# A graph-attention and graph-convolution kernel: stack semaphores per head, a rebuilt entry, and the convolution's first step prepared in the last attention batch

## The chip, the cores and the metric

The kernel runs on 1 core of one Trainium2 chip. The metric is the device time of one execution in microseconds (us), lower is better. The chip's five engines are named as the profile names them: PE (TensorE matmuls; PEld is its weight load), DVE (VectorE), ACT (ScalarE), POOL (GpSimd) and SP (SyncE, which here issues nearly all DMAs).

## The reference

Input x has 16 batches of 512 rows and 384 columns, and adj holds a 512x512 matrix for each. Two layers follow, each behind a layer norm with relu and each with a residual:

```python
h = maximum(layernorm(x), 0)
q, k, v = split_heads(h @ Wq + bq), ...        # 12 heads of 32
scores = q @ k.T / sqrt(32) + beta * adj       # masked where adj is 0
x = x + softmax(scores) @ v
h = maximum(layernorm(x), 0)
for l in range(2):                             # the convolution
    a = softmax(h @ h.T / sqrt(384)) * adj
    attn = a / (a.sum(-1) + 1e-10)
    ctx = (attn * upper) @ (h @ wl.T + bl) + diag(attn) * (h @ ws.T + bs) + (attn * lower) @ (h @ wr.T + br)
    h = relu(layernorm(ctx) * g + beta)
out = x + h
```

## The kernel before

The program has two phases, `attention_phase` and `convolution_phase`. Each is one block with a program for every engine; all engines meet in a barrier at the end of a block. Rows are cut into R=4 tiles of 128, columns into C=3 chunks of 128. Products that need full precision are made of three matmuls of float32r parts (hi x lo, lo x hi, hi x hi; `TERMS`), and so weights and features are held as `_hi` and `_lo`, the rest after rounding.

**Attention.** `walk` runs batch 0, a loop of seven pairs of batches, batch 15 (the last) and a tail. A batch is 48 *units*: unit n is head group t = n // 16, row tile r and head 4t + n % 4. The body of each engine is one loop over *steps* n = 0..47, and tables of numbers say which other work is put into which step (`QK_STEPS`, `V_STEPS`, `HT_STEPS`, `OUT_STEPS`, ...). In a step PE makes the scores of unit n (L369, into one of two banks), transposes the exponentials of unit n-3 (L380) and, every eighth step, multiplies two groups with v (L396). DVE adds the mask and takes the minimum (L616), ACT takes the exponential (L502), and ACT or, for 12 units of `DVE_UNITS`, DVE moves the transposed block out (L495, L625). The projections for head groups 1 and 2 stand in steps 0 to 14 of the batch itself, those of group 0 and of v for the next batch in steps 19 to 46, as do the next batch's norm and the transposes of h.

**The stack.** The operands of a scores matmul are four stacked parts of q and k. They come from `a_qk_src` by DMA: `stack_group` has 4 heads x 4 pieces, 16 DMAs of 128 KB, all issued by SP. One semaphore per group t counts them (`stack_in[t]`), and PE waits for all 16 at the group's first unit, steps 0, 16 and 32. SP works through one queue: load of x, stack of group 1, stores of x1 (the attention layer's result, in DRAM), loads of x_res and adj, stack of group 2, stack of group 0 of the next batch.

**The entry.** Before `walk` there is a prologue: x, three weight matrices, small constants, adj and x_res are loaded; batch 0 is normalised; its h is transposed (L332, 12 transposes), made relu and split by ACT and DVE; ACT and DVE split the weights; PE projects q, k (L338) and v (L345); ACT and DVE move q and k; SP stacks group 0. POOL turns adj into the mask `neg_adj` (L303, L307, L310, each over the whole 128x2048).

**The end of attention.** The tail transposes the last context blocks back through one bank (`OUT_BANK`, L420), DVE scales (L585), POOL adds the residual (L319), SP stores x1 and waits until the stores have landed. In the last batch SP also loads the first convolution layer's weights and x1 of batch 0 ahead of stack group 2.

**Convolution.** Batches go in pairs, each with four steps s (layer x batch). A step makes u = h h^T (L966, with transposes L971), copies, negates and exponentiates it, multiplies it with adj (L1178), makes 12 products of h with the weights (L979, biases added by DVE in L1200), transposes the weights of the mix (L996), mixes (L1012) and norms. Before its `walk` the block makes the identity and the masks on POOL, transposes nine chunks of the first layer's weights (L938), splits them (L1046 on ACT, L1124 on DVE), norms batch 0 (L1131 to L1147), transposes its h (L952) and splits that. The second layer's nine chunks are transposed between the first step's products (`CHUNK_AFTER`). DVE and ACT wait for all constants ahead of `walk`.

## Time and profile before

| | us |
|---|---|
| median of 3 runs (lowest, highest) | 2426.15 (2425.77, 2426.6) |
| the profiled execution, its own time | 2425.03 |
| its span, first to last instruction | 2423.3 |
| attention, up to the barrier at its end | 1150.9 |
| convolution, from there | 1272.4 |

The span is what the trace shows; 1.7 us of the profiled execution lie around it, and the median of the runs is 1.1 us above that execution. PE is busy for 97% of the span, so a wait of PE is the thing to look for: time that PE sits idle, or runs at half of its clock, is time of the kernel. The clock that the chip granted PE is in the page's second part and in the windows (1.00 is 2.4 GHz, 0.50 is 1.2 GHz). A timeline row gives the start, the time from start to end, the engine, line and tiles, how many instructions it merges, and in brackets the idle time before it with what ended it. Matmuls overlap their neighbours, so their pace is the distance of their starts.

### The profile page before, as it was taken

The page shows a single profiled execution, that of the slowest core. Times are in us where ns is not written, and L with a number is a line of the kernel's source. Part 1 is how long each engine was busy: PE and PEld are TensorE (multiplying, and loading weights), DVE is VectorE, ACT ScalarE, POOL GpSimd, SP SyncE. Part 2 cuts the span into 40 slices and gives each one's busy share as a digit, 9 for nine tenths or more (in the row PEclk, how much of TensorE's full clock was granted, in tenths as well). Part 3 has the DMA queues.
Part 4 walks back from the last instruction along what each step waited for, and adds up shares of the span by engine and source line. Part 5 has one row for each costly group of instructions (what it writes and reads, how often), then busy time and mean ns, then how long its engine had stood idle before and what let it go on. Part 6 is the DMA issues. An engine that isn't in the chain of part 4 may idle for free.

```text
span 2423.3 us, 59812 instructions
## 1 busy us (share of the span) xinstructions
PE 2343.9 (97%) x19446; PEld 2153.1 (89%) x19446; DVE 1833.5 (76%) x4567; ACT 1397.3 (58%) x3174; POOL 924.0 (38%) x957
## 2 busy tenths in 40 slices
PE   6999999999999999997999999999999999999998
PEld 5888888888888888885899999999999999999998
DVE  4777777777777777775768778788687786977867
ACT  3888888888888888886333343333333333333232
POOL 2223332133233331220344545454454545454544
PEclk8999999999999999998999999999999999999999
...
DMA packets 123598, 207.14 MB, mean 85 GB/s; under 512 B 18416, under 2 KB 63984, under 8 KB 123376
## 3 DMA queue, kind: packets, MB, share of 16 engines
...
q14 instruction: 95, 0.78, 0.1%
...
## 4 chain that ended last, share of the span: by engine, by line
PE 45%; DVE 3%; issue 3%; POOL 1%; ACT 0%; DVEq 0%; POOLq 0%; ACTq 0%
PE b_ps_rows L979 22%; PE b_ps_mixed L1012 11%; PE b_ps_u L966 8%; PE b_ps_t L996 2%; PE b_ps_t L952 1%; DVE b_z L1147 1%; PE b_ps_u L971 1%; POOL b_at_diag L882 1%; DVE b_h_lo L1153 1%; DVE b_bn_m L1225 0%; DVE b_mixed L1218 0%; POOL b_rows L896 0%; POOL b_rstd_x L860 0%; DVE b_at L1205 0%; ACT b_at L1090 0%
## 5 line engine op out<-in xcount | busy, mean ns | idle before, releaser
L502 ACT ACTIVATE a_probs<-a_probs,a_neg_max 128x512 f32<-128x512 f32 x768 | 555.0, 724 | 79.8 <-DVE a_neg_max L616 76.9
L380 PE MATMUL a_ps_probs_t<-a_ident,a_probs 128*128 128x128 f32 x3072 | 463.2, 273 | 4.7 <-ACT a_probs_t L495 3.9
L380 PEld LDWEIGHTS a_ps_probs_t<-a_ident,a_probs 128*128 128x128 f32 x3072 | 379.1, 141 | 80.3 <-ACT a_probs L502 6.8
L896 POOL TENSOR_TENSOR b_rows<-b_full,b_rows 128x384 fp32r<-128x384 f32 x256 | 278.4, 1087 | 351.8 <-ACT b_rows L1083 351.7
L979 PE MATMUL b_ps_rows<-b_w_hi,b_h_lo 128*128 128x384 f32 x1152 | 401.6, 349 | 0.0
L495 ACT ACTIVATE a_probs_t<-a_ps_probs_t 128x512 f32<-128x512 f32 x576 | 342.9, 595 | 87.9 <-PE a_ps_probs_t L380 85.4
L979 PE MATMUL b_ps_rows<-b_w_hi,b_h_hi 128*128 128x384 f32 x1152 | 387.6, 336 | 0.0
L979 PE MATMUL b_ps_rows<-b_w_lo,b_h_hi 128*128 128x384 f32 x1152 | 387.5, 336 | 0.0
L369 PE MATMUL a_ps_scores<-a_stack 128*128 128x512 f32 x768 | 341.0, 444 | 33.5 <-DMA a_stack<-a_qk_src 29.1
L616 DVE CUSTOM_DVE_ANT_0 a_probs<-a_ps_scores,a_neg_adj_odd 128x512 f32<-128x512 f32 x384 | 260.0, 685 | 104.6 <-PE a_ps_scores L369 97.8
L616 DVE CUSTOM_DVE_ANT_0 a_probs<-a_ps_scores,neg_adj_or_x 128x512 f32<-128x512 f32 x384 | 259.7, 684 | 90.7 <-PE a_ps_scores L369 88.2
L1083 ACT ACTIVATE b_rows<-b_full 128x384 fp32r<-128x384 f32 x256 | 134.2, 524 | 322.5 <-DVE b_full L1200 320.7
L319 POOL TENSOR_TENSOR a_x<-a_x,a_x_res 128x384 f32<-128x384 f32 x64 | 65.3, 1020 | 557.3 <-DVE a_x L585 557.3
L1012 PE MATMUL b_ps_mixed<-b_rows,b_at 128*128 128x384 f32 x1152 | 227.1, 340 | 0.2 <-DVE b_w_lo L1124 0.2
L979 PEld LDWEIGHTS b_ps_rows<-b_w_lo,b_h_hi 128*128 128x128 f32 x1152 | 217.1, 188 | 0.0
L979 PEld LDWEIGHTS b_ps_rows<-b_w_hi,b_h_lo 128*128 128x128 f32 x1152 | 216.7, 188 | 0.4 <-DVE b_full L1200 0.4
L979 PEld LDWEIGHTS b_ps_rows<-b_w_hi,b_h_hi 128*128 128x128 f32 x1152 | 216.4, 188 | 0.0
L369 PEld LDWEIGHTS a_ps_scores<-a_stack 128*128 128x128 f32 x768 | 145.5, 190 | 68.4 <-DVE a_neg_max L616 29.1
L889 POOL TENSOR_TENSOR b_rstd_m<-b_var_m,b_minus_half 128x1 f32<-128x1 f32 x128 | 99.3, 775 | 268.8 <-DVE b_var_m L1234 268.8
L1012 PEld LDWEIGHTS b_ps_mixed<-b_rows,b_at 128*128 128x128 f32 x1152 | 199.5, 188 | 0.5 <-DVE b_w_lo L1124 0.5
L882 POOL TENSOR_TENSOR b_at_diag<-b_at,b_masks 128x256 fp32r<-128x256 f32 x256 | 189.8, 762 | 9.6 <-DVE b_at L1205 8.2
L1200 DVE TENSOR_TENSOR b_full<-b_ps_rows,b_bias 128x384 f32<-128x384 f32 x256 | 141.8, 554 | 66.5 <-PE b_ps_rows L979 66.1
...
## 6 DMA issues: line engine op xcount, KB each, us to landing
...
x_dram<-a_x SPq DMA_DIRECT2D x64, 192.0 KB, 2.0
out_dram<-z_or_y SPq DMA_DIRECT2D x64, 192.0 KB, 2.3
...
```

What stands on the lines that cost most here:

```text
L369: nc.tensor.matmul(ps_scores[n % 2][:, :], stack[:, h, 0, cols(r)], stack[:, h, 1, :], start=True, stop=True).then_inc(scores_mm, 1)
L380: last = nc.tensor.transpose(ps_probs_t[u % 2][:, cols(k)], probs[:, u % 4, cols(k)], ident[:, :])
L495: act.activation(probs_t[:, u % RING, :, :], ps_probs_t[u % 2][:, :].rearrange("p (k q) -> p k q", k=R), ACT.Copy).then_inc(pt_by_act, 1)
L502: act.activation(probs[:, n % 4, :], probs[:, n % 4, :], ACT.Exp, scale=-1.0, bias=neg_max[:, n:n + 1], accum_out=row_sum[:, par, r, h:h + ...
L616: nc.vector.tensor_tensor_reduce(out=probs[:, n % 4, :], in0=ps_scores[n % 2][:, :], in1=neg_adj[par][:, r], scale=1.0, scalar=3.0e38, op0 ...
L882: last = pool.tensor_tensor(at_diag[:, r, side, :, :], at[:, r, :, r, :].bitcast(F32), masks[:, side, :].unsqueeze(1).to_broadcast([P, 2, ...
L896: pool.tensor_tensor(rows[:, m, 1, r, :], full[:, k % 4, :], rows[:, m, 0, r, :].bitcast(F32), ALU.subtract).then_inc(rows_lo, 1)
L966: last = nc.tensor.matmul(ps_u[r % 2][:, first:N], h_part[a][:, c, cols(r)], h_part[b][:, c, first:N], start=(c == 0 and n == 0), stop=(c ...
L979: last = nc.tensor.matmul(ps_rows[k % 2][:, 0:D], h_part[a][:, c, cols(r)], w_part[b][:, l, m, c, :], start=(c == 0 and n == 0), stop=(c = ...
L1012: last = nc.tensor.matmul(ps_mixed[r % 2][:, 0:D], weights[:, a, :], rows[:, side, b, k, :], start=(j == 0 and n == 0), stop=(j == len(blo ...
L1083: act.activation(rows[:, m, 0, r, :], full[:, k % 4, :], ACT.Copy).then_inc(rows_hi, 1)
L1200: nc.vector.tensor_tensor(to, ps_rows[k % 2][:, 0:D], bias[:, l, m, :], ALU.add).then_inc(full_ready, 1)
```

## The change

1. **A stack semaphore per head.** `stack_in[t]` becomes `stack_in[t][j]`; PE waits for the four DMAs of one head at the first unit of that head (steps 0, 1, 2, 3, 16, ...). ACT, which must not overwrite `a_qk_src` before it is read, waits for all four.
2. **The entry.** The weights are loaded into `a_probs_t`, which leaves the mask tile free. PE runs 36 matmuls of the identity with itself ahead of the transposes of h and 12 behind them (`WARM_UP`). ACT splits the weights before relu instead of after. DVE splits Wq before h, and scales the constants last. POOL makes the mask row tile by row tile, and DVE waits for one row tile at a time (`neg_first`). x of batch 1 is loaded before the stack. The first stack is issued by two engines: heads 0 and 2 by SP, heads 1 and 3 by ACT.
3. **The last batch prepares the convolution.** In batch 15, steps that held the next batch's work now hold x1 of batch 0 (loaded at the start of that batch, before stack group 1, together with the weights), its norm, nine chunks of first-layer weights (transposed by PE, split by DVE alone), the transposes of h and their split. POOL makes the masks at the entry. Identity, masks, h and the first layer's weight tiles are shared by both phases.
4. **The tail and the seam.** The last context transposes go to banks 2, 0, 1, 2, and only the fourth waits for a scale; DVE adds the residual of row tiles 1 and 3, POOL that of 0 and 2. x1 shares its tile with `mixed`, and the scores banks become the banks of u: PE makes the first two blocks of u before the barrier. The wait for the stores moves to SP's queue in the convolution, behind the load of adj and of the first layer's biases. DVE waits for those biases (`bias_in`) ahead of `walk`, and DVE and ACT for the other constants at step s=1.

The diff, cut to its core:

```diff
-            for ch in range(C):
-                relu_h(0, ch)
-            for m in range(3):
-                act.wait_ge(weights_in[m], 16)
-                act.activation(w_hi[:, m], w_raw[m], ACT.Copy, scale=W_SCALE[m]).then_inc(w_hi_ready, 1)
+            for m in range(3):
+                weights_hi(m)
+            for ch in range(C):
+                relu_h(0, ch)
             act.wait_ge(consts_ready, 2)
             for m in range(2):
                 move_qk(0, 0, 0, m, False)
+            stack_first_heads(act, (1, 3))
             walk(act, body)
...
-                        if r == 0 and h % HG == 0:
-                            pe.wait_ge(stack_in[t], b * 16 * DMAS_PER_GROUP + 16 * DMAS_PER_GROUP)
+                        if r == 0:
+                            pe.wait_ge(stack_in[t][h % HG], b * PER_HEAD + PER_HEAD)
...
             pe.wait_ge(ident_ready, 2)
+            for n in range(WARM_UP[0]):
+                nc.tensor.matmul(ps_scores[n % 2][:, 0:P], ident[:, :], ident[:, :], start=True, stop=True)
             pe.wait_ge(z_ready, R)
...
+        NEXT_STATS_STEPS, NEXT_AGGR_STEPS = [3, 7, 9, 15], [10, 14, 15, 15]
+        CHUNK_STEPS = [16, 17, 18, 20, 21, 23, 25, 26, 27]
+        NEXT_Z_STEPS, NEXT_HT_STEPS = [20, 27, 27, 30], [31, 32, 34]
...
+                if cur and not nxt:
+                    sp.wait_ge(ht_mm, NB * C)
+                    sp.wait_ge(neg_ready, NB)
+                    sp.wait_ge(shifted, b * UN)
+                    for r in range(R):
+                        sp.dma_start(next_x[:, r, 0:D], x1_v[0][:, r]).then_inc(hand_over.x1_loaded, 16)
+                    for w, tile in zip(next_matrices, next_raw):
+                        sp.dma_start(tile, ...).then_inc(hand_over.weights_in, 16)
...
+                        if n - 2 in CHUNK_STEPS:
+                            chunk_lo(CHUNK_STEPS.index(n - 2))
+                        if n - 1 in CHUNK_STEPS:
+                            chunk_hi(CHUNK_STEPS.index(n - 1))
...
             walk(pe, body)
+            pe.wait_ge(h_hi_ready, NB * C + C)
+            pe.wait_ge(h_lo_ready, NB * C + C)
+            pe.wait_ge(shifted, NB * UN)
+            similarity_block(nc, hand_over, 0, (h_hi, h_lo), C, U_FIRST_BLOCK[0] * P, N).then_inc(hand_over.u_mm, 1)
+            similarity_block(nc, hand_over, 1, (h_hi, h_lo), C, U_FIRST_BLOCK[1] * P, N)
...
             load_adj(0, 0)
+            for m, v in enumerate((bl, br, bs)):
+                sp.dma_start(bias[:, 0, m, :], v[0].partition_broadcast(P)).then_inc(bias_in, 16)
+            sp.wait_ge(hand_over.x1_free, hand_over.x1_stored)
...
-            for r in range(R):
-                stats_of_x(0, 0, r)
-            moments_of_x(0, 0)
-            for n in range(SECOND):
-                ...
-            dve.wait_ge(consts_in, 16 * (3 * L + 4))
+            dve.wait_ge(bias_in, 16 * 3)
             walk(dve, pair)
```

Where it moves instructions, the engines' queues read as follows; a row is line, instruction, written and read tiles, and the size. ACT's queue in the entry, from its first instruction, before:

```order
L464 ACT_TABLE_LOAD
L464 ACTIVATE a_h_hi<-a_ps_mm 128x512 x3
L518 ACTIVATE a_w_hi<-neg_adj_or_x 128x1152
L518 ACTIVATE a_w_hi<-a_neg_adj_odd 128x1152
L518 ACTIVATE a_w_hi<-a_x 128x1152
L475 ACTIVATE a_qk_src<-a_ps_mm,a_bias_qk 128x512 x2
```

and after:

```order
L631 ACT_TABLE_LOAD
L631 ACTIVATE w_hi<-a_probs_t 128x1152 x3
L575 ACTIVATE h_hi<-a_ps_mm 128x512 x3
L587 ACTIVATE a_qk_src<-a_ps_mm,a_bias_qk 128x512 x2
L240 DMA a_stack<-a_qk_src 32x2x512 x2
L240 DMA a_stack<-a_qk_src 32x1024
L240 DMA a_stack<-a_qk_src 32x2x512 x3
L240 DMA a_stack<-a_qk_src 32x1024
L240 DMA a_stack<-a_qk_src 32x2x512
```

The weights now stand ahead of relu, and ACT issues eight stack DMAs ahead of its first exponential.

DVE's queue in the last batch from step 15 on, before. The first row is the last split of q and k; a unit of the mask is two rows, the second of which reads the minimum:

```order
L556 SCALAR_TENSOR_TENSOR a_qk_src<-a_ps_mm,a_bias_qk,a_qk_src 128x512
L616 ISA a_probs,a_neg_max<-a_ps_scores,a_neg_adj_odd 128x512
L616 ISA a_neg_max 128x1
L616 ISA a_probs,a_neg_max<-a_ps_scores,a_neg_adj_odd 128x512
L616 ISA a_neg_max 128x1
```

and after, from step 17 on, where the units are L779:

```order
L682 CAST w_hi<-a_ps_mm 128x384
L779 ISA a_probs,a_neg_max<-ps_scores_or_u,a_neg_adj_odd 128x512
L779 ISA a_neg_max 128x1
L688 TENSOR_TENSOR w_lo<-a_ps_mm,w_hi 128x384
L682 CAST w_hi<-a_ps_mm 128x384
L779 ISA a_probs,a_neg_max<-ps_scores_or_u,a_neg_adj_odd 128x512
L779 ISA a_neg_max 128x1
L688 TENSOR_TENSOR w_lo<-a_ps_mm,w_hi 128x384
```

Nine such pairs of a cast and a subtraction stand between the units of steps 17 to 29.

PE's queue at the seam, before, from the last context transposes to u (L74 ends the one block, L923 starts the other, and the barrier lies between):

```order
L420 MATMUL a_ps_mm<-a_ident,a_ctx_t 128x128 x12
L74 UNCONDITIONAL_BRANCH
L923 UNCONDITIONAL_BRANCH
L938 MATMUL b_ps_rows<-b_ident,z_or_y 128x128 x6
L938 MATMUL b_ps_u<-b_ident,z_or_y 128x128 x3
L938 MATMUL b_ps_u<-b_ident,adj_or_delta 128x128 x3
L938 MATMUL b_ps_rows<-b_ident,adj_or_delta 128x128 x6
L938 MATMUL b_ps_u<-b_ident,x_or_own 128x128 x6
L938 MATMUL b_ps_rows<-b_ident,x_or_own 128x128 x3
L952 MATMUL b_ps_t<-b_ident,b_z 128x128 x12
L966 MATMUL b_ps_u<-b_h_hi,b_h_lo 128x512
```

and after, from the last three of u's first 18 matmuls, which stand right behind the context transposes:

```order
L39 MATMUL ps_scores_or_u<-h_hi,h_lo 128x384
L39 MATMUL ps_scores_or_u<-h_lo,h_hi 128x384
L39 MATMUL ps_scores_or_u<-h_hi 128x384
L100 UNCONDITIONAL_BRANCH
L1075 UNCONDITIONAL_BRANCH
L1114 MATMUL ps_scores_or_u<-ident,b_u 128x128
L39 MATMUL ps_scores_or_u<-h_hi,h_lo 128x256
```

Twenty-seven transposes of weights and twelve of h have left the place between the barrier and u, and 18 of u's matmuls stand ahead of the barrier.

## Rows read from the trace of the kernel before

**Rows 1.** The page, part 1: busy time, share of the span, instructions.
```profile
PE 2343.9 (97%) x19446; PEld 2153.1 (89%) x19446; DVE 1833.5 (76%) x4567; ACT 1397.3 (58%) x3174; POOL 924.0 (38%) x957
```
**Rows 2.** Windows: stretch, length, busy by engine, granted clock, DMA share, GB/s.
```profile
32.00:34.00 2.00, 0.00 (x0) 0.00 (x0) 0.00 (x0) 0.00 (x0) 2.00 (x1) 0.62 0.98 217
200.64:1022.30 821.66, 807.42 (x8856) 690.24 (x8856) 637.70 (x1657) 713.85 (x1730) 228.34 (x108) 1.00 0.58 144
1135.40:1146.13 10.73, 6.14 (x90) 4.30 (x90) 3.67 (x9) 4.89 (x12) 1.99 (x2) 0.96 0.04 16
```
**Rows 3.** Waits, whole span: who waited for whom, us in total, times, longest.
```profile
PE a_ps_scores L369 <- DMA a_stack<-a_qk_src: 29.1, 17, 7.7
...
PEld a_ps_scores L369 <- issue: 11.5, 50, 1.8
```
**Rows 4.** Timeline of the entry: start, length, engine, line, tiles, idle before.
```profile
9.67 1.65 DVE L542 TENSOR_SCALAR z_or_y<-x_or_own,a_mean_var,a_rstd 128x384 f32<-128x384 f32 x4 [1.61 <-POOL a_rstd L292]
14.02 1.87 DVE L548 SCALAR_TENSOR_TENSOR a_h_lo<-a_ps_mm,a_h_hi 128x512 fp32r<-128x512 f32 x3
15.98 1.36 DVE L642 SCALAR_TENSOR_TENSOR a_w_lo<-neg_adj_or_x,a_w_hi 128x1152 fp32r<-128x1152 f32 x1
17.48 0.77 PE L338 MATMUL a_ps_mm<-a_h_hi,a_w_lo 128*128 128x512 f32 x1 [3.22 <-DVE a_w_lo L642]
22.51 0.39 PE L338 MATMUL a_ps_mm<-a_h_hi,a_w_lo 128*128 128x512 f32 x1
22.74 0.40 PE L338 MATMUL a_ps_mm<-a_h_lo,a_w_hi 128*128 128x512 f32 x1
24.11 0.69 ACT L475 ACTIVATE a_qk_src<-a_ps_mm,a_bias_qk 128x512 fp32r<-128x512 f32 x1 [1.66 <-PE a_ps_mm L338]
24.83 0.75 DVE L556 SCALAR_TENSOR_TENSOR a_qk_src<-a_ps_mm,a_bias_qk,a_qk_src 128x512 fp32r<-128x512 f32 x1 [1.50 <-ACT a_qk_src L475]
25.68 10.38 SPq L221 DMA_DIRECT2D a_stack<-a_qk_src  x16
38.02 0.79 PE L369 MATMUL a_ps_scores<-a_stack 128*128 128x512 f32 x1 [7.70 <-DMA a_stack<-a_qk_src]
43.01 0.79 PE L369 MATMUL a_ps_scores<-a_stack 128*128 128x512 f32 x1 [1.22 <-DVE a_neg_max L616]
```
**Rows 5.** Timeline of PE: step 16 of batch 0, step 32 of the last batch.
```profile
64.72 0.50 PE L369 MATMUL a_ps_scores<-a_stack 128*128 128x512 f32 x1 [1.89 <-DMA a_stack<-a_qk_src]
...
1116.71 0.79 PE L369 MATMUL a_ps_scores<-a_stack 128*128 128x512 f32 x1 [4.29 <-DMA a_stack<-a_qk_src]
```
**Rows 6.** Timeline of the last batch: PE behind ACT, and the issue of group 2.
```profile
1098.00 16.91 SPq L221 DMA_DIRECT2D a_stack<-a_qk_src  x16
...
1102.81 0.63 PE L380 MATMUL a_ps_probs_t<-a_ident,a_probs 128*128 128x128 f32 x4 [0.33 <-ACT a_probs_t L495]
1103.99 0.63 PE L380 MATMUL a_ps_probs_t<-a_ident,a_probs 128*128 128x128 f32 x4 [0.33 <-ACT a_probs_t L495]
```
**Rows 7.** Timeline of the tail and the seam.
```profile
1142.47 0.55 PE L420 MATMUL a_ps_mm<-a_ident,a_ctx_t 128*128 128x128 f32 x3 [0.72 <-ACT a_ctx_t L512]
1146.13 0.90 PE L420 MATMUL a_ps_mm<-a_ident,a_ctx_t 128*128 128x128 f32 x3 [0.65 <-DVE a_x L585]
1152.55 0.78 SPq L822 DMA_DIRECT2D b_bias<-in_L_gnn_bs_dram  x1
1158.57 1.01 DVE L1124 TENSOR_TENSOR b_w_lo<-b_ps_u,b_w_hi 128x384 fp32r<-128x384 f32 x2
1168.04 0.69 DVE L1169 TENSOR_SCALAR_CACHE_REDUCE adj_or_delta<-b_u 128x512 f32<-128x512 f32 x1 [5.33 <-ACT b_u L1067]
1172.18 0.42 PE L979 MATMUL b_ps_rows<-b_w_hi,b_h_lo 128*128 128x384 f32 x1
1174.02 0.56 DVE L1200 TENSOR_TENSOR b_full<-b_ps_rows,b_bias 128x384 f32<-128x384 f32 x1 [0.28 <-PE b_ps_rows L979]
```
**Rows 8.** The page, part 6: DMA issues, KB each, us to landing.
```profile
b_bias<-in_L_gnn_bs_dram SPq DMA_DIRECT2D x2, 192.0 KB, 6.1
```

367 lines of the change are left out of this document (230 added, 137 removed).

## The prediction

> **What bounds the kernel now.** I read the page's first part, then the windows by stage, then what PE waited for, then the timelines of the places where PE was idle or slow. PE is busy for 97% of the span [rows 1], and in the steady attention batches for 807.42 of 821.66 us at full clock [rows 2]. The convolution is denser still and the change leaves its loop alone. So a gain has to come out of PE's idle and half-clock time, and this lies in four places: the entry, one wait a batch at step 16, the last batch, and the seam between the phases. Elsewhere other engines' work costs nothing as long as it stays under PE's.
>
> **The waits for the stack.** PE waited 29.1 us, in 17 pieces, for the stack's DMAs [rows 3]. Single rows give 7.70 at the entry [rows 4], 1.89 at step 16 of batch 0 and 4.29 at step 32 of the last batch [rows 5]. 29.1 - 7.7 - 1.9 - 4.3 leaves 15.2 us in 14 pieces of about 1.1, one at step 16 of nearly every batch. There a whole group was needed while its 16th DMA was landing. The first head's four DMAs land twelve issues earlier, at 0.65 us each (10.38 for 16, rows 4), or 7.8 us, and each later head is needed a step later. So no per-head wait can take the old one's place. What is late next is ACT: right behind step 16 it has no idle time while PE has light steps, and it is busy for 713.85 of 821.66 us over all [rows 2]. Bounds: all 15.2 us come back, or, where ACT was nearly late already, 5 us. I take 60%, **-9 us**. The added waits (nine a batch on PE, nine on ACT) ride on instructions that wait anyway.
>
> **The entry.** Step 2's scores started at 43.01 us [rows 4]; I work that row out anew.
> DVE ends z at 11.3. Wq's split (1.36) follows at once since ACT has split the weights while it had nothing else, then the three h_lo (1.87): 14.6 instead of 17.48 for PE's first projection [rows 4]. The 18 projections of q and k took until 23.9, or 6.4 us, most of them at half clock; two of the last, at full clock, start 0.23 apart (22.51, 22.74). If the warm-up matmuls keep the clock all 18 take 4.1, to 18.7. DVE still has two weight splits (2.7) and the constants ahead of the first q move, to 17.6, so that move (0.69 + 0.75) ends by 19.1 and the second, behind PE, at 20.5. Cold, it is 22.3. I take 20.9 for the start of the stack, against 25.68: -4.8.
> The stack itself took 10.38 us to issue and 2 more to land. In the middle of that time the DMA engines were busy for 0.98 [rows 2], so a second issuing engine has nearly nothing to add: heads 2 and 3 land at 20.9 + 12.3 = 33.2. By those rows the two issuers share the same rate. The Trainium skill says the same ("DMA: Bandwidth & Descriptors", section "Issuing engines are not separate DMA queues"): issuing on two engines saves sequencer time alone. By that page the stack's 12.3 us stay; if issuing were what limits, they would be 7.2.
> Step 2 needs head 2: 33.2 instead of 43.01, or -9.8, since x of batch 1, for which DVE held unit 0 back, is there long before, and POOL's row tile 0 takes a quarter of its 13.6 us. ACT is through its eight issues by about 31, ahead of step 3's need. With the 1.89 us at step 16 and 1 us of cold matmuls, the entry gives **-12.7**. Bounds: -10 (clock lost, ACT held by its own issues) and -18 (the stack at twice the pace).
>
> **The last batch.** The 4.29 us wait goes, and with it some 4.4 us at half clock behind it, worth about 1. Against that stands DVE's new work in steps 17 to 35: 18 operations of 128x384 at 0.48 (two took 1.01, [rows 7]) are 8.6 us, four norms 1.9, three h splits 2.0. From step 16 to 31 DVE would have 16 units of 0.69, three copies of 0.65 and most of that: about 23.5 us. Before, these 16 steps took 18.6, ACT's pace (PE behind ACT, 1.18 a unit from 1102.81 to 1103.99, rows 6). So DVE sets the pace there and the batch loses 5 us, which the wait and the clock give back. PE's 39 transposes lie in the time it waits for DVE. DVE also waits up to 2 us at step 3 for x1, issued by SP only at the batch's start; PE's context burst of 1.9 us covers it. Stack group 2, which took 16.91 us to issue beside the weights' loads [rows 6], now stands alone and is early. Sum **0**, bounds -4 (PE and DVE interleave well) and +6 (each DVE queue entry adds to PE's wait).
>
> **The seam.** I follow PE's third product of the first convolution step, which started at 1172.18 + 2 x 1.57 = 1175.3 (the first product of nine matmuls ends 0.28 ahead of DVE's 1174.02, so 384 columns pass in 0.17; rows 7). The first context transposes start at 1142.47 [rows 7]; with four banks the rest follow in 1.8 us instead of 4.6, to 1144.2. The 18 matmuls of u (nine of 512 columns, nine of 384) take 9 x 0.23 + 9 x 0.17 = 3.6, to 1147.8. DVE's and POOL's adds and SP's store issues end within that time, and the landing of the stores is waited for no longer. The barrier then opens at 1148.3 instead of 1150.9. PE's rest of u and two products last until 1155. But DVE is held ahead of its loop by the first layer's biases, behind 1 MB of adj in SP's queue: before, the third was issued 1.6 us behind the barrier and took 6.1 to land [rows 8], so 1148.3 + 7.7 = 1156. From DVE's first negation to the first bias add ended 6.5 us before (1168.04 to 1174.58), part of it waiting for PE; six operations of 0.69 and the add are 4.9. I take 5.3: the third product starts at 1161.3, -14.0. PE then sat idle for 6 us and works at half clock at first, as it did behind the 4.29 us wait: +2.2. The rest of the step is as before. **-11.8**, bounds -7 and -16.
> What speaks against it: the Trainium skill ("TensorE: Matmul & The Clock Gate", Part 4) holds that transposes do not count as activity for the clock. Between 1135.40 and 1146.13 PE had little but transposes and was granted 0.96 [rows 2], so the row leans the other way, but the last three transposes took 0.90 against 0.55 [rows 7].
>
> **Sum.** -9 - 12.7 + 0 - 11.8 = -33.5 us against the profiled execution's 2425.03 (span 2423.3): 2391.5, and with the 1.1 us by which the median lies above it, **2392.6**.
>
> **The rivals.**
> - *Everything comes back* (0.18). Waits for the stack give 15.2, the entry 17, the seam 14: -46, **2380**. For it speaks how full PE is in the steady batches [rows 2], with nothing else near it; against it the DMA share and the bias wait.
> - *The seam runs cold* (0.10). If transposes keep no clock, u's 18 matmuls take 6.7 us instead of 3.6, and the barrier and the biases move with them: +3.1, **2395.7**. It lies beside my forecast, but shows in the granted clock.
> - *DVE and ACT take the gain* (0.17). DVE paces the last batch (+6), ACT keeps two thirds of the waits (-5), the entry is cold (-10) and the seam gives 7: -16, **2410**. For it speaks ACT's pace of 1.18 us a unit in the last batch [rows 6].
> - *The added waits cost PE* (0.05). Nine more waits a batch, 144 in all, at the scores matmul. If each broke the pull-ahead of weight loads, PE would stand for the issue. Rows 3 have 11.5 us in 50 such gaps, 0.23 each, up to 1.8. At 0.23 the 144 cost 33 us and the gain is gone; above it the kernel is slower, at 0.3 us each it is 43 us more than my forecast, **2436**. Against it: the other 39 scores matmuls of a batch wait as well and show no gap.
>
> **How the numbers follow.** My forecast has 0.50, from 2385 to 2401. The range must hold 0.8: it leaves out half of the first rival, the last one and part of the third, 2379 to 2409. It takes in the bounds of each term but not all of them on one side. A difference under 0.2%, 4.9 us, is about what a measurement of this kernel can't tell from none. Faster has 0.93, the same 0.03, slower 0.04.
>
> **What would show it.** Right: no wait of the scores matmul for a stack DMA at steps 16 and 32; step 2's scores near 33 us; DVE without idle time in steps 17 to 29 of the last batch; the barrier near 1148 less what came before it, and DVE's first operation of the convolution 7 to 8 us behind it, with PE idle ahead of the third product. Wrong: a new wait of PE for exponentials behind step 16 as long as the old one, warm-up matmuls that end so early that the clock is at 0.50 again when z is ready, or a last batch longer by more than 6 us.

## The result, and the profile after

| us | before | after |
|---|---|---|
| median, both kernels on one chip | 2426.38 | 2409.36 |
| lowest and highest (4 runs each) | 2425.77, 2430.09 | 2407.88, 2411.21 |
| the profiled execution | 2425.03 | 2410.11 |
| its span | 2423.3 | 2408.3 |

The ratio is 0.9929, with a 95% interval of 0.9916 to 0.9942: 17 us faster. The prediction said 2392.6, with a range up to 2409.0; the measured median lies 0.4 us above its end, and the gain is half of the 33.5 us that the sum gave. The direction was right. Four terms of the sum came out lower than forecast, and the largest miss is that of the waits for the stack, which has the wrong sign.

The page's first part and the waits of PE over the whole span (who waited for whom: us in total, times, longest), to be held against [rows 1] and [rows 3]:

```profile
PE 2347.4 (97%) x19542; PEld 2158.3 (90%) x19542; DVE 1837.9 (76%) x4578; ACT 1393.7 (58%) x3165; POOL 926.0 (38%) x961
```

```profile
PE a_ps_mm L409 <- DVE a_qk_src L695: 14.8, 14, 1.1
PE b_ps_rows L1122 <- DVE b_full L1337: 8.2, 6, 5.5
PE ps_scores_or_u L459 <- DMA a_stack<-a_qk_src: 4.6, 2, 2.4
```

The 29.1 us of DMA waits have shrunk to 4.6, all of it at the entry. But a new wait has come, and it has the size and the number of the steady part of the old one: 14 times 1.06 us, PE ahead of the transposes of h (L409) for DVE's last split of q and k (L695). Before, that wait took 0.24 us in one batch.

I set the two traces side by side at the starts of seven instructions of PE (timelines of PE; the last row is the span):

| at the start of | before | after | gained since the row above |
|---|---|---|---|
| transposes of h, batch 0 | 65.49 | 55.71 | 9.8 |
| transposes of h, batch 14 | 1023.08 | 1016.08 | -2.8 |
| step 16 of the last batch | 1092.88 | 1086.02 | -0.1 |
| scores of step 47, last batch | 1134.95 | 1126.61 | 1.5 |
| third product of the convolution | 1175.38 | 1156.08 | 11.0 |
| first mixing matmul | 1196.12 | 1178.65 | -1.8 |
| end | 2423.3 | 2408.3 | -2.5 |

So 9.8 at the entry (forecast 12.7), minus 2.8 in fourteen steady batches (forecast plus 9), 1.3 in the last batch (forecast 0), 9.1 in the seam (forecast 11.8), and 2.5 lost in a convolution loop that the change leaves alone (forecast 0). Together that is 15.0 but for rounding, the spans' difference.

The timeline of the entry (start, length, engine, line, tiles, idle before), against [rows 4]:

```profile
1.59 10.39 PE L547 MATMUL ps_scores_or_u<-ident 128*128 128x128 f32 x72 [1.59 <-POOL ident L328]
11.82 1.47 PE L409 MATMUL a_ps_mm<-ident,z_or_y 128*128 128x128 f32 x12
13.09 1.89 DVE L674 SCALAR_TENSOR_TENSOR h_lo<-a_ps_mm,h_hi 128x512 fp32r<-128x512 f32 x3 [0.47 <-ACT h_hi L575]
13.13 2.84 PE L552 MATMUL ps_scores_or_u<-ident 128*128 128x128 f32 x24
15.73 0.48 PE L415 MATMUL a_ps_mm<-h_hi,w_lo 128*128 128x512 f32 x1
21.69 8.49 SPq L240 DMA_DIRECT2D a_stack<-a_qk_src  x8
21.70 8.64 ACTq L240 DMA_DIRECT2D a_stack<-a_qk_src  x8
28.74 0.50 PE L459 MATMUL ps_scores_or_u<-a_stack 128*128 128x512 f32 x1 [2.37 <-DMA a_stack<-a_qk_src]
33.82 0.79 PE L459 MATMUL ps_scores_or_u<-a_stack 128*128 128x512 f32 x1 [2.25 <-DMA a_stack<-a_qk_src]
```

The projections start at 15.73, not at 14.6: DVE's h_lo ended at 14.98, but the second warm-up held PE until about 15.7 (its last pass starts at 15.70). The stack is issued at 21.69 (forecast 20.9) and the scores of step 2 start at 33.82 (forecast 33.2, before 43.01).

The timeline of the seam, against [rows 7]:

```profile
1134.14 1.74 PE L513 MATMUL a_ps_mm<-ident,a_ctx_t 128*128 128x128 f32 x12 [0.72 <-ACT a_ctx_t L626]
1139.22 0.34 PE L39 MATMUL ps_scores_or_u<-h_hi 128*128 128x384 f32 x1
1142.42 0.40 SPq L967 DMA_DIRECT2D b_adj_even<-in_adj_dram  x1
1143.89 1.84 SPq L984 DMA_DIRECT2D b_bias<-in_L_gnn_bs_dram  x1
1151.44 0.69 DVE L1306 TENSOR_SCALAR_CACHE_REDUCE adj_or_delta<-b_u 128x512 f32<-128x512 f32 x1 [12.66 <-DMA b_bias<-in_L_gnn_bs_dram]
1156.08 0.69 PE L1122 MATMUL b_ps_rows<-w_hi,h_lo 128*128 128x384 f32 x1 [5.50 <-DVE b_full L1337]
```

It is the wait that was forecast, at the place that was forecast: DVE is held for the third of the biases, and PE's third product behind it. The times are longer. SP's first DMA behind the barrier stands 2.9 us behind u's last matmul (1139.56 to 1142.42), where I had allowed 0.5 (what these 2.9 us are stands in the section on the seam); DVE starts 9.0 us behind that DMA's issue, where I had 7.7 from the barrier.

### The profile page after: what moved, and what is told of

Same layout as the page of the kernel before. It is cut to its first block, busy times and chain, and to the rows that moved or that the text cites. A ratio compares the mean times of both kernels' runs of the same rounds, so it can differ in the third digit from the quotient of the medians.

```text
span 2408.3 us, 60142 instructions
## 1 busy us (share of the span) xinstructions
PE 2347.4 (97%) x19542; PEld 2158.3 (90%) x19542; DVE 1837.9 (76%) x4578; ACT 1393.7 (58%) x3165; POOL 926.0 (38%) x961
## 3 DMA queue, kind: packets, MB, share of 16 engines
q10 hardware_dynamic: 576, 1.05, 0.2%
## 4 chain that ended last, share of the span: by engine, by line
PE 43%; DVE 4%; issue 3%; POOL 1%; DMA 0%; DVEq 0%; ACT 0%; SPq 0%; POOLq 0%; ACTq 0%
PE b_ps_rows L1122 22%; PE b_ps_mixed L1155 11%; PE ps_scores_or_u L39 6%; PE b_ps_t L1139 2%; PE b_ps_t L1099 1%; DVE b_z L1284 1%; DVE b_bn_m L1362 1%; DVE x_or_mixed L1355 1%; PE ps_scores_or_u L1114 1%; POOL b_at_diag L1033 1%; DVE h_lo L1290 1%; DVE z_or_y L1382 0%; DVE adj_or_delta L1306 0%; POOL b_rows L1047 0%; DMA b_bias<-in_L_gnn_bs_dram 0%
## 5 line engine op out<-in xcount | busy, mean ns | idle before, releaser
L470 PE MATMUL a_ps_probs_t<-ident,a_probs 128*128 128x128 f32 x3072 | 461.5, 273 | 3.5 <-ACT a_probs_t L609 2.5
L470 PEld LDWEIGHTS a_ps_probs_t<-ident,a_probs 128*128 128x128 f32 x3072 | 377.3, 140 | 79.4 <-issue 4.3
L459 PE MATMUL ps_scores_or_u<-a_stack 128*128 128x512 f32 x768 | 337.9, 440 | 9.0 <-DMA a_stack<-a_qk_src 4.6
L779 DVE CUSTOM_DVE_ANT_0 a_probs<-ps_scores_or_u,neg_adj_or_x 128x512 f32<-128x512 f32 x384 | 259.8, 684 | 94.4 <-PE ps_scores_or_u L459 89.7
L779 DVE CUSTOM_DVE_ANT_0 a_probs<-ps_scores_or_u,a_neg_adj_odd 128x512 f32<-128x512 f32 x384 | 260.1, 685 | 90.3 <-PE ps_scores_or_u L459 84.5
L1122 PE MATMUL b_ps_rows<-w_hi,h_lo 128*128 128x384 f32 x576 | 202.0, 351 | 8.2 <-DVE b_full L1337 8.2
L1122 PE MATMUL b_ps_rows<-b_w_hi,h_lo 128*128 128x384 f32 x576 | 200.2, 348 | 0.0
L1122 PE MATMUL b_ps_rows<-w_hi,h_hi 128*128 128x384 f32 x576 | 194.1, 337 | 0.0
L1122 PE MATMUL b_ps_rows<-w_lo,h_hi 128*128 128x384 f32 x576 | 193.6, 336 | 0.0
L1122 PE MATMUL b_ps_rows<-b_w_hi,h_hi 128*128 128x384 f32 x576 | 193.3, 336 | 0.0
```

The source lines that it names most:

```text
L459: nc.tensor.matmul(ps_scores[n % 2][:, :], stack[:, h, 0, cols(r)], stack[:, h, 1, :], start=True, stop=True).then_inc(scores_mm, 1)
L470: last = nc.tensor.transpose(ps_probs_t[u % 2][:, cols(k)], probs[:, u % 4, cols(k)], ident[:, :])
L779: nc.vector.tensor_tensor_reduce(out=probs[:, n % 4, :], in0=ps_scores[n % 2][:, :], in1=neg_adj[par][:, r], scale=1.0, scalar=3.0e38, op0 ...
L1122: last = nc.tensor.matmul(ps_rows[k % 2][:, 0:D], h_part[a][:, c, cols(r)], w_part[b][l][:, m, c, :], start=(c == 0 and n == 0), stop=(c = ...
```

## Where the 15 us of waits went

Three things stand side by side at step 16: the stack's DMAs, the split of q and k, and ACT's queue. The timeline of the changed kernel in one steady batch, from the last projection of step 14 to the transposes of step 16:

```profile
395.75 0.40 PE L415 MATMUL a_ps_mm<-h_hi,w_hi 128*128 128x512 f32 x1
396.31 0.72 ACT L616 ACTIVATE a_probs<-a_probs,a_neg_max 128x512 f32<-128x512 f32 x1
...
397.02 0.68 ACT L587 ACTIVATE a_qk_src<-a_ps_mm,a_bias_qk 128x512 fp32r<-128x512 f32 x1
397.74 0.75 DVE L695 SCALAR_TENSOR_TENSOR a_qk_src<-a_ps_mm,a_bias_qk,a_qk_src 128x512 fp32r<-128x512 f32 x1 [0.43 <-ACT a_qk_src L587]
398.54 0.66 PE L409 MATMUL a_ps_mm<-ident,z_or_y 128*128 128x128 f32 x4 [1.06 <-DVE a_qk_src L695]
```

The projection is done at 396.15, ACT takes it over only behind an exponential, at 397.02, and DVE follows. Theory A says that this wait is the whole story: it was there before, covered by the DMA wait, and the edit uncovered it. It can be taken away without a race: the transposes of step 16 go into the bank of q, which has long been free; only those of step 17 go into the bank of k. Theory B is my forecast (60% of the waits come back). Four kernels tell, two by two.

**Semaphores per head on the kernel before.**

```diff
-                        if r == 0 and h % HG == 0:
-                            pe.wait_ge(stack_in[t], b * 16 * DMAS_PER_GROUP + 16 * DMAS_PER_GROUP)
+                        if r == 0:
+                            pe.wait_ge(stack_in[t][h % HG], b * PER_HEAD + PER_HEAD)
```

> The kernel before, with nothing changed but the stack's semaphores: one per head instead of one per group. Theory A (the waits change places): PE's wait at step 16 for the stack DMA goes, but one step's work later the transposes of h, which start in the bank that q uses, stand behind the last split of q and k by DVE; in the changed kernel this wait is 1.06 us, 14 times, 14.8 us in all, as much as the DMA waits were. So the 15.2 us of DMA waits become about 15 us of waits for DVE and the time stays within 3 us of before: 2423 to 2429. Theory B (my forecast's term): the waits go and 60% stay gone, -9 us, 2417. At step 32 of the last batch the 4.29 us wait for the head should shrink, worth 1 to 3 us under either.

Measured: ratio 0.9993 (0.9984 to 1.0003). The wait changed its name and kept its size (the second row is what is left of the DMA waits):

```profile
PE a_ps_mm L333 <- DVE a_qk_src L559: 14.7, 14, 1.1
...
PE a_ps_scores L370 <- DMA a_stack<-a_qk_src: 4.2, 2, 2.7
```

**Bank by bank on the kernel before, bank by bank with semaphores per head, and bank by bank on the changed kernel.** The edit is the same in all three:

```diff
                             if ch == 0:
                                 pe.wait_ge(z_ready, c * R + R)
-                                pe.wait_ge(qk_lo, c * 2 * G)
+                                pe.wait_ge(qk_lo, c * 2 * G - 1)
...
+                            if ch == 1:
+                                pe.wait_ge(qk_lo, c * 2 * G)
```

> The kernel before with its group semaphores, but the transposes of h wait less: the first chunk, in the bank of q, waits for the split of q alone, and only the second, in the bank of k, for the split of k. Theory A: nothing to gain, since the DMA wait at step 16 stands ahead of it: within 1 us of before, and the 14 DMA waits keep their 15 us.

> Both edits together on the kernel before. Theory A: each wait was hidden behind the other, so only together do they bring time: up to 15 us, I expect 8 to 14 less than before (2412 to 2418), batches of about 67.2 us instead of 68.1, and a remaining wait at step 17 for the split of k of some tenths. Rival C (ACT or DVE set the pace of the steps around 16 and PE's wait only reappears a step later): within 3 us of before.

> The changed kernel (2409.4 us) with the transposes of h, and in the last batch the first chunk of weights, waiting for the split of q alone, the next chunk for that of k. Theory A: the 14.8 us of waits for DVE at step 16 and the 1.1 us each in batch 0 and in the last batch come back, 9 to 16 us: 2394 to 2400. Rival C: they reappear a step later and the time stays within 3 us of 2409.

Measured: 0.9999 (0.9990 to 1.0009), 0.9982 (0.9972 to 0.9992) and 0.9930 (0.9913 to 0.9946). The second is 3 to 4 us, where I had expected 8 to 14; the last is the ratio of the changed kernel itself. In the last, PE's waits for DMA and for the split are both gone from the batches, and a batch still takes 67.98 us where it took 68.11. Theory A falls too: what the first two edits free goes to a third. PE's largest wait in the batches of that kernel (120 to 1070 us) names it, ACT's move of the transposed block:

```profile
PE a_ps_probs_t L472 <- ACT a_probs_t L613: 5.1, 15, 0.4
```

The windows of a steady batch of that kernel (length, busy time and count of PE, PEld, DVE, ACT, POOL, granted clock, DMA share, GB/s):

```profile
176.70:184.69 7.99, 7.99 (x103) 6.63 (x102) 5.66 (x17) 6.14 (x15) 4.77 (x6) 1.00 0.83 182
184.69:196.35 11.66, 11.22 (x124) 9.04 (x123) 8.84 (x23) 11.65 (x28) 0.00 (x0) 1.00 0.90 259
196.35:244.40 48.05, 47.82 (x510) 41.10 (x509) 37.63 (x97) 40.92 (x100) 13.70 (x3) 1.00 0.47 112
```

In the middle window, steps 12 to 20, ACT is busy for 11.65 of 11.66 us. A step costs it 1.18 us, and 1.66 with a relu of h. PE is busy for 96% of that window as well, which is why the whole batch reads as a PE-bound one; but there it follows ACT. Theory C: ACT is the third, and only all three together hold PE.

**Two of ACT's copies to DVE**, alone and with the banks:

```diff
-        DVE_UNITS = [2, 17, 25, 27, 29, 32, 34, 36, 37, 39, 40, 46]
+        DVE_UNITS = [2, 14, 16, 17, 25, 27, 29, 32, 34, 36, 37, 39, 40, 46]
```

> The changed kernel (0.993 of before), with the transposed exponentials of units 14 and 16 moved out by DVE instead of ACT; the transposes of h still wait for both splits. Where the two wait edits did nothing together, ACT was without a gap from step 12 to 20 of each batch (11.7 us), at 1.19 and then 1.66 us a step. Theory C (ACT paces these steps, and the waits of PE only name its queue): taking 2 x 0.48 us from ACT behind the last move of k changes nothing at step 16 itself (the 1.06 us waits stay), but shortens steps 17 to 20: 5 to 13 us less than the changed kernel over 15 batches, ratio to before 0.988 to 0.991. Theory A (PE's wait for the split of k alone): nothing, ratio 0.993.

> The changed kernel with units 14 and 16 on DVE and with the transposes of h in the bank of q waiting for the split of q alone. Theory C: ACT's 0.96 us per batch come back whole, 15 x 0.96 = 14 us less than the changed kernel, ratio to before 0.986 to 0.989, batches of 67.1 instead of 68.0 us. If something else paces these steps (DVE, which then has up to 1.9 us a step in steps 18 to 20): ratio 0.992 to 0.994.

Measured: 0.9931 (0.9914 to 0.9947) alone, against my range of 0.988 to 0.991; 0.9890 (0.9873 to 0.9906) together, its upper end. Alone, each batch keeps 68.09 us; together they take 67.47, 0.64 less. I had expected the 0.96 us that ACT saves whole; the time comes back for two thirds. In the stretch from 186 to 198 us ACT is then busy for 10.67 of 12.00 us and PE for 11.83, so PE's own work is the bound. The edit alone gives nothing; I read it as the same coupling (with the wait at step 16 in place, ACT is through earlier and gets its next work later), which no further run shows.

**All three on the kernel before, and the same with the group semaphores left.** This prices the first part of the change where nothing else holds step 16:

> The kernel before with semaphores per head, the transposes of h waiting bank by bank, and units 14 and 16 moved out by DVE. Two of these together took nothing from a batch (68.0 us), the last two in the changed kernel took 0.6. Theory C (DMA wait, split wait and ACT's queue stand side by side at step 16, and a batch gets shorter only when all three are gone): batches of 67.5 us, 14 x 0.6 = 8 us below the kernel with the first two edits, 2411 where before is 2424, ratio 0.993 to 0.996.

> The same with the group semaphores left as before: what the semaphore per head is worth once nothing else holds step 16. Theory C: the DMA waits at step 16 stay at about 1.1 us and hold the batch at 68.1, as before; ratio 0.999 to 1.001, and the difference to the run before it, 6 to 9 us, is what the first part of the change can bring. If it is 67.5 here as well, the semaphores per head bring nothing even then.

Measured: 0.9950 (0.9931 to 0.9968) and 0.9987 (0.9977 to 0.9998). PE's waits in the second:

```profile
PE a_ps_scores L369 <- DMA a_stack<-a_qk_src: 30.6, 18, 7.7
```

From the transposes of batch 0 to those of batch 14 the first takes 949.2 us, the second 957.5, and the kernel before 957.6. So a semaphore per head is worth 8.3 us, close to the 9 that I had put down, but only where ACT's queue and the split of k are out of the way. Where they are not, on the kernel before, it is worth nothing clear of noise (0.9993 above); the changed kernel with group semaphores was not run. Taken together, each edit and each pair that was run gives 0 to 4 us, and all three give 10 (2424.8 to 2414.8). In the first kernel a batch that doesn't cross the loop's edge took 67.78 us, not the expected 67.5.

## The entry

**Without the warm-up matmuls** (`WARM_UP = [0, 0]`), **without the second warm-up** (`[36, 0]`), **and the first stack issued by SP alone.**

```diff
-        WARM_UP = [36, 12]
+        WARM_UP = [0, 0]
```

> The changed kernel without its warm-up matmuls (48 fewer matmuls of the identity, whose results nothing reads). My step: with the clock kept the 18 projections of q and k take 4.1 us instead of 6.4, the stack is issued at 21.7 us, cold it is about 23; the transposes of h take 2.8 instead of 1.5. I expect the stack's issue 1.0 to 2.0 us later, and the kernel 1 to 2.5 us slower than the changed kernel. If the warm-up's own length (the second 12 ran until 15.97, where the projections wanted to start at 15.0) cost more than it gave: no change or faster.

> The changed kernel without the second warm-up (12 matmuls of the identity behind the transposes of h, whose results nothing reads). DVE's last h_lo ended at 14.98 and the projections started at 15.1 to 16.6 us, held by that warm-up's end. Without it: projections at 15.0 to 15.2, some at half clock if the clock falls in the gap of 1.9 us; the stack's issue between 20.8 and 22.3. Also a shorter PE program, so the back edges of the attention loop may go from 69.2 towards 68.4: 0 to 5 us less than the changed kernel.

> The changed kernel, the first stack issued by SP alone, heads 0 to 3 in order, instead of by SP and ACT. My step: the DMA engines limit (16 issues took 10.4 us on one queue before, at a DMA share of 0.98), so a second issuing engine brings next to nothing: step 2's scores within 1 us of 33.8. The trace of the changed kernel shows its two queues through in 8.6 us. Rival: issuing limits in part; then the issue takes 10.4 again, head 2 lands about 0 to 1 us later, head 3 about 1.8 later, unit 0's scores earlier (head 0's four DMAs are not shared with head 1), and the kernel is 0 to 2 us slower.

```diff
-            stack_first_heads(sp, (0, 2))
+            stack_first_heads(sp, (0, 1, 2, 3))
...
-            stack_first_heads(act, (1, 3))
```

Measured: 0.9929 (0.9911 to 0.9947), 0.9914 (0.9897 to 0.9932) and 0.9921 (0.9902 to 0.9939). The stack's issue in the three, in this order, from their timelines:

```profile
23.21 8.59 SPq L240 DMA_DIRECT2D a_stack<-a_qk_src  x8
```

```profile
20.60 8.58 SPq L240 DMA_DIRECT2D a_stack<-a_qk_src  x8
```

```profile
22.41 10.38 SPq L240 DMA_DIRECT2D a_stack<-a_qk_src  x16
```

In the first two the rows show SP's eight DMAs alone; ACT issues the other eight beside them. The warm-up does what it should: without it the stack is issued at 23.2, with it at 21.7 (21.1 to 22.5 in eight profiles of kernels with this entry). Its second part does some harm: without it the issue is at 20.6, near the 20.9 of the prediction, and although PE stands idle for 1.9 us ahead of the projections (until 14.64) they start 0.23 us apart, as at full clock. The three ratios of whole kernels don't follow these numbers, since something else moved too (next two sections).

The second issuing engine does not bring the last data sooner, and it brings the first data later. Scores of PE with one queue:

```profile
32.05 0.80 PE L459 MATMUL ps_scores_or_u<-a_stack 128*128 128x512 f32 x1 [1.23 <-DMA a_stack<-a_qk_src]
34.73 0.79 PE L459 MATMUL ps_scores_or_u<-a_stack 128*128 128x512 f32 x1 [0.60 <-DMA a_stack<-a_qk_src]
```

These are steps 2 and 3. With one queue the scores of steps 0 to 3 start 4.5, 7.2, 9.6 and 12.3 us behind the first issue (22.41), one head after the other. With two they start 7.1, 8.1, 12.1 and 14.0 us behind it (21.69), since the heads land in pairs. By the transposes of batch 0 the two are nearly level again (33.6 and 34.0 us behind the first issue). That the last data comes no sooner is what [rows 2] had said with a DMA share of 0.98, and what the Trainium skill says under "DMA: Bandwidth & Descriptors", "Issuing engines are not separate DMA queues": DMAs of different issuing engines run on the same DMA engines and interleave. The trace agrees, and it shows what the interleaving costs where the first head is needed before the last.

## The loops' back edges

The last row of the table of marks was unexpected: the convolution's loop has the same instructions and takes 2.5 us longer. I measured each step of it, from the first mixing matmul to the next. Within the loop it is 38.6 to 38.7 us in both kernels. The five steps that cross the loop's back edge take 39.67 before and 40.68 after, which is 5.0 us; the step that leaves the loop gives 2.1 of them back (41.68 before, 39.55 after), and the rest lies in tenths elsewhere. At the edge DVE sits idle ahead of its first negation, though ACT's copy was done at 1465.88. Timelines of DVE in the changed kernel and in the kernel before, at the same edge:

```profile
1466.17 0.61 DVE L1382 SCALAR_TENSOR_TENSOR z_or_y<-z_or_y,b_rstd_m,b_shift_row 128x384 f32<-128x384 f32 x1
1468.24 0.69 DVE L1306 TENSOR_SCALAR_CACHE_REDUCE adj_or_delta<-b_u 128x512 f32<-128x512 f32 x1 [1.46 <-ACT b_u L1205]
```

```profile
1483.83 0.61 DVE L1245 SCALAR_TENSOR_TENSOR z_or_y<-z_or_y,b_rstd_m,b_shift_row 128x384 f32<-128x384 f32 x1
1484.47 0.69 DVE L1169 TENSOR_SCALAR_CACHE_REDUCE adj_or_delta<-b_u 128x512 f32<-128x512 f32 x1
```

Theory: the place of a loop in its engine's program decides what the jump back costs. Rivals: the load of adj at the edge, and the programs of the other engines, which moved as well. The test shifts one program and changes nothing else:

```diff
             for done, count in ((stats_x, R), (aggr_x, R), (z_ready, R), (h_lo_ready, C)):
                 dve.sem_inc(done, count)
+            for _ in range(16):
+                dve.sem_inc(settled_dve, 1)
```

> The changed kernel with 16 increments of a semaphore that nobody waits for in DVE's program, ahead of the convolution's first step; nothing else. The convolution's steps at the loop's back edge took 39.66 us before and 40.65 after (38.6 within the loop), with DVE 1.46 us idle at its first negation although ACT's copy was done, in a loop whose instructions are unchanged; two kernels whose convolution is the same word for word took 40.3 and 40.4 there. If the place of DVE's loop in its program decides (where the jump lands in what is fetched), shifting it by 16 instructions changes the five edges by some tenths up to 1 us each and DVE's idle time with them, 0 to 5 us in all. If something else (SP's load of adj at the edge, contention) decides: the edges stay at 40.6 to 40.9.

```diff
+            for _ in range(16):
+                pe.sem_inc(spare, 1)
             pe.wait_ge(ident_ready, 2)
             for n in range(WARM_UP[0]):
```

> The changed kernel with 16 increments of a semaphore that nobody waits for at the start of PE's program. In the attention loop the batch that crosses the back edge takes 69.2 us in the changed kernel and 68.1 without the edge; before it was 68.7, and without the warm-up matmuls 68.4. If PE's place in the program decides, the edges move by some tenths (68.4 to 69.5) with everything else as it is. If they stay at 68.8 to 69.3, the place is not it, or 16 is no shift that counts.

Measured: with DVE shifted, 0.9928 (0.9908 to 0.9947); its idle time is gone and the five edges take 40.05 instead of 40.68. From the first mixing matmul to the end it is 1227.4 us against 1229.65, 2.3 us less. (Its attention phase came out later by 1.7 at the first mixing matmul, which hides them in the total.) So DVE's place in its program costs 0.6 us at each edge, and adj is not it.

It is not the whole of it: 40.05 is still 0.4 above the 39.67 of before. With semaphores per head alone, which leave DVE's program as it is, the five edges take 40.35. The page's part 3 tells what else changed (queue: packets, MB, share), before and with semaphores per head alone:

```profile
q8 instruction: 127, 2.08, 0.4%
```

```profile
q8 instruction: 172, 2.82, 0.5%
```

In the changed kernel it is 180. The 45 packets that the added waits bring do not lie in the attention loop, where the waits are: from 123 to 1016 us it is 84 packets before and 85 with them. They lie in the convolution loop, whose code is the same. The DMA view from 1450 to 2250 us, which lies in that loop, has a single instruction queue before, and two with semaphores per head:

```profile
q14 instruction: 26, 0.21, 0.1%
```

```profile
q8 instruction: 46, 0.75, 0.4%
q14 instruction: 25, 0.20, 0.1%
```

So before, what q8 loads stayed loaded while the loop went round, and now nine packets of 16 KB are loaded again in each turn. All three kernels with 127 packets (before, bank by bank alone, and all but the semaphores) have edges of 39.67; the other seventeen, with 172 to 180, have 40.04 to 40.81. That these loads are what lengthens the edges is not shown by an edit of its own.

With PE shifted by 16 such instructions: 0.9977 (0.9965 to 0.9989), 9 to 12 us slower than the changed kernel. PE's waits there:

```profile
PE a_ps_mm L416 <- issue: 9.0, 6, 1.8
...
PE ps_scores_or_u L550 <- issue: 3.3, 1, 3.3
```

The second row is the time from the span's start to PE's first matmul, 3.29 us; in the changed kernel that was 1.59, so the shift costs 1.7 there. The batches that cross the back edge of the attention loop, each mean over six, and those that don't:

| kernel | across the edge | within |
|---|---|---|
| before | 68.69 | 68.20 |
| semaphores per head alone | 68.44 | 68.13 |
| changed kernel | 69.24 | 68.11 |
| without warm-up | 68.44 | 68.10 |
| without the second warm-up | 68.43 | 68.10 |
| 16 instructions more on PE | 70.02 | 68.11 |

Four more kernels have PE's program of the changed kernel as it is (one queue, DVE shifted, and the two of the next section). Their edges take 68.78, 68.86, 69.08 and 68.88, so the 69.24 is the highest of five and such a mean is good to 0.2 or 0.3. The 12 warm-up matmuls at the start of the program cost 0.35 to 0.8 us at each of six edges of a loop that comes after them, 2 to 5 us, which is as much as all warm-ups earn at the entry (batch 0's transposes at 57.6 without them, at 53.9 to 56.9 with them); the totals (0.9929 with both warm-ups, 0.9929 without any, 0.9914 without the second) don't separate.

The Trainium skill has the rule, under "Runtime: NRT & Kernel Launch", "Instruction fetch mechanics": instructions come in blocks of 16 KiB, and a taken branch whose target isn't among the blocks held must wait for a load. The trace agrees on the size of a packet (2.08 MB in 127 packets is 16 KB each) and with stalls that follow a shift by 16 instructions; which block was missing where, no run here shows.

## The seam

**The 2.9 us ahead of SP's first DMA.** The barrier waits for the last engine, and that is SP: it has issued its last store at 1139.28 and comes to its own end of the block only at 1142.07, when PE, ACT, DVE and POOL are done since 1139.6. In between it waits for nothing that the profile names; one packet of q14, an instruction queue, falls into these 2.8 us. The kernel that issues the first stack by SP alone has another program on SP and no such gap. SP's rows there:

```profile
1133.56 2.77 SPq L300 DMA_DIRECT2D x_dram<-x_or_mixed  x4
1136.86 0.40 SPq L966 DMA_DIRECT2D b_adj_even<-in_adj_dram  x1
```

Its last store is issued at 1136.33, u ends at 1136.62, and adj follows 0.24 us behind u. So the barrier itself costs 0.24 us at most; in the other thirteen kernels with this seam SP stands for 2.8 to 2.9 us. From the last scores to the first mixing matmul this kernel takes 49.3 us where the changed one takes 52.0, and its edges are the 68.78 of the section before. Both go the way of its lower time (0.9921 for 0.9929, with intervals that overlap); its queue need not be the reason.

**The wait for the biases at the first bias add:**

```diff
-            dve.wait_ge(bias_in, 16 * 3)
             walk(dve, pair)
...
                     negate_u(e, 3)
+                    if s == 0 and not leading:
+                        dve.wait_ge(bias_in, 16 * 3)
                     add_bias(e, l, 0)
```

> The changed kernel; DVE waits for the first layer's biases right ahead of the first bias add instead of ahead of its whole loop. If the landing of the biases behind adj is what held the third product (DVE's first operation at 1151.4, barrier at 1142.2, third product at 1156.1), the negations now start about 1 us behind the barrier, the first add follows the landing at once, and the third product starts 3.5 to 4.5 us earlier: 3 to 4.5 us less than the changed kernel. If DVE's code or u were the bound instead: nothing.

**The biases also ahead of adj in SP's queue**, and DVE's four negations and the first bias add ahead of the first weighing, in the first step only:

```diff
-            load_adj(0, 0)
             for m, v in enumerate((bl, br, bs)):
                 sp.dma_start(bias[:, 0, m, :], v[0].partition_broadcast(P)).then_inc(bias_in, 16)
+            load_adj(0, 0)
...
+                    if s == 0 and not leading:
+                        negate_u(e, 2)
+                        negate_u(e, 3)
+                        dve.wait_ge(bias_in, 16 * 3)
+                        add_bias(e, l, 0)
+                        weigh(i, e, q, 0)
+                        weigh(i, e, q, 1)
```

> The changed kernel with the biases loaded ahead of adj behind the barrier, the wait moved as in the run before, and the four negations and the first bias add of the first step ahead of the first weighing with adj. The biases then land 5 to 6 us behind the barrier, before PE has made two products (8.4 us behind it), so PE's 5.5 us wait for the bias add goes altogether and the clock stays up: 5.5 to 8 us less than the changed kernel.

Measured: 0.9919 (0.9902 to 0.9935) and 0.9915 (0.9899 to 0.9932), so the second edit adds nothing clear of noise. By their traces (that of the second is of its slowest execution), from the last scores to the first mixing matmul: 52.0 us in the changed kernel, 46.2 with the wait moved, 51.8 with the new order as well. The first gain is larger than expected: 4.2 at the third product, as forecast, and 1.7 more behind it, where PE is granted 1.00 in the first 5 us behind the third product's start, for 0.64 behind the 5.5 us wait in the changed kernel. The second edit failed, and its trace says why. Timeline of DVE, then of PE:

```profile
1148.53 0.56 DVE L1337 TENSOR_TENSOR b_full<-b_ps_rows,b_bias 128x384 f32<-128x384 f32 x1 [1.96 <-DMA b_bias<-in_L_gnn_bs_dram]
1151.33 0.69 DVE L1315 CUSTOM_DVE_ANT_0 adj_or_delta<-adj_or_delta,b_adj_even 128x512 f32<-128x512 f32 x1 [2.25 <-DMA b_adj_even<-in_adj_dram]
```

```profile
1152.87 0.55 PE L1085 MATMUL b_ps_mixed<-ident,x_or_mixed 128*128 128x128 f32 x3 [1.86 <-DMA x_or_mixed<-in_L_gnn_Wl_dram]
```

The biases were issued from 1140.54 on and were there at 1148.5 all the same. Behind the barrier SP issues adj, the biases, three matrices and x1 within 10 us, and the view's DMA share is 1.05 and 1.07, that is, full; what is issued first does not land much sooner, and what is pushed back (adj and the weights, for which DVE and PE wait in the rows above) is late in its turn.

## Everything together

**Banks, two copies to DVE, and the bias wait at its place:**

> The changed kernel with three edits: units 14 and 16 moved out by DVE, the h transposes (and first weight chunks) waiting bank by bank, and the wait for the biases moved to the first bias add. The gains lie at different places and should add: about 9 us from the batches (67.5 instead of 68.1 us, 14 batches) and 4 to 6 from the seam, together with code that is placed otherwise, worth 2 either way: 2393 to 2399 where the changed kernel takes 2409, ratio to before 0.985 to 0.989.

**The same without the second warm-up, and with 32 instead of 36 matmuls in the first** (`[36, 0]` and `[32, 0]`):

> The kernel with all three edits (2392.0, 0.986 of before), and without the second warm-up of 12 matmuls. Its batches across the back edge took 68.2 where the others take 67.5; without the second warm-up PE's program is shorter, and in the changed kernel that took the edge from 69.2 to 68.4. If this shift is as good here: 2 to 4 us less, 2388 to 2391. As the place of the edge is what decides and I cannot compute it, up to 5 us more is possible as well.

> The same with 32 warm-up matmuls instead of 36 ahead of the transposes of h: they end at about 10.8 us instead of 12.0, so the transposes start with z at 11.3 to 11.4, half a microsecond earlier, if the clock holds. Expected 0 to 1 us below the run before it in the entry, and again another place for PE's loop, 68.0 to 69.5 us for the batch across the edge.

Measured: 2391.95, ratio 0.9864 (0.9846 to 0.9882), beside 2425.0 for the kernel before on the same chip; then 2390.54, 0.9858 (0.9841 to 0.9874), and 2387.29, 0.9850 (0.9833 to 0.9866), beside 2423.3 on theirs. The gains of the first of the three add up: its trace has 11 us in the batches (949.6 for 960.4), 6 in the seam and 2 in the convolution, whose edges take 40.04 here, and gives 1.6 back in the last batch. Without the second warm-up the batches across the edge take 67.93 instead of 68.24. With 32 matmuls the transposes of h start at 11.26 instead of 11.63 and the stack's issue at 20.46 instead of 20.89. The 3 us between these two lie in the entry (batch 0's transposes at 52.05 for 55.21), in which profiles of one and the same entry differ by as much, so they are not the edit's for certain. The last kernel beats the changed one by 0.8%.

## Why the prediction missed, step by step

- **The waits for the stack (-9, got +2.8): the step that failed.** It read that no per-head wait can take the old one's place, which held, and that ACT is late next, which held too. It failed in the size: "where ACT was nearly late already, 5 us" as the lower bound. It was 0, because the work behind step 16 was already waiting for ACT *while* PE waited for the DMA. The trace of before has the rows that say so (timelines of DVE and PE in one batch):

```profile
406.31 0.75 DVE L556 SCALAR_TENSOR_TENSOR a_qk_src<-a_ps_mm,a_bias_qk,a_qk_src 128x512 fp32r<-128x512 f32 x1 [0.42 <-ACT a_qk_src L475]
406.80 0.50 PE L369 MATMUL a_ps_scores<-a_stack 128*128 128x512 f32 x1 [1.40 <-DMA a_stack<-a_qk_src]
407.57 0.60 PE L332 MATMUL a_ps_mm<-a_ident,z_or_y 128*128 128x128 f32 x4
```

  Step 16 starts at 406.80, DVE's split of k ends at 407.06, and the transposes that need it start at 407.57. So 0.5 us of this 1.4 us wait could come back at most, and with the bank wait gone as well ACT's queue still held the steps (0.9930, where the changed kernel has 0.9929). The +2.8 is that zero and the back edges (below); in four more profiles with PE's program unchanged the same stretch takes 957.5 to 959.3 us, for 960.4 here and 957.6 before, so the term is 0 to +2.8. I looked for what PE waits for next, and not for how late each of the other inputs of step 16 and 17 was. The third rival, *DVE and ACT take the gain* at 2410, names this mechanism and hits the time, and its entry of -10 was met; but it left 5 us to this term, and made up for them with a last batch of +6 that did not come, so it was right in part by chance.
- **The entry (-12.7, got -9.8).** The scores of step 2 came at 33.82 for 33.2. The term counted 1.89 us of DMA wait at step 16 of batch 0 as gained; the same exchange took it back, 1.1 us at the same place (PE ahead of the transposes at 55.71). 0.7 of the rest is the second warm-up. Four later profiles of the same entry gave 53.9 to 56.9 for the transposes of batch 0, so the term is good to 1.5 us.
- **The last batch (0, got -1.3).** DVE paces the steps with the chunks and the splits of h, as forecast: DVE waits for nobody from 1089 to 1107, and PE waits four times for the minimum there, up to 0.4 us each. PE and DVE interleaved a little better than in the sum. The 1.1 us at step 16 is there too, in front of the first chunk.
- **The seam (-11.8, got -9.1).** Mechanism and clock as forecast (the third product behind the biases, 1.8 us of cold clock for 2.2). Two sizes were off: 2.9 us from u to the first DMA where I had 0.5, since SP comes 2.8 us late to the barrier (where it does not, it is 0.24), and 9.0 us to the landing of the biases where I had 7.7 from a row in which the queue was less full. DVE's row of operations took 4.6, for 5.3.
- **The convolution's loop (0, got +2.5), and the attention's edges.** Not in the sum. Six of the attention's edges at 0.55 us above those of before are 3.3 us, and they turn a zero into +2.8; by the other four profiles they are 0.1 to 0.4 us above, or 0.5 to 2.3 us.
- **The other rivals.** Not everything came back: the first term alone rules that out. The seam didn't run cold: u's eighteen matmuls took 3.9 us for 3.6. The row that the prediction set against this rival was misread: of PE's 90 instructions between 1135.40 and 1146.13, 64 are matmuls of the context. A stretch with nothing but transposes is there as well: from 1152.58 PE ran only those, and the granted clock rose from 0.50 in 1154:1155 to 1.00 in 1156:1157. The added waits cost PE nothing at the scores matmul; with them alone the batches across the attention's edge are shorter (68.44 for 68.69), and the convolution's edges longer (40.35 for 39.67).

Open: why two kernels with the same attention code differ by up to 1 us in single batches across the edge (68.72 to 69.72 within one profile of the changed kernel), which engine's code q8 loads in the convolution loop, and what SP stands for ahead of the barrier. None of it was tried.
